# A vision tower's depthwise convolution, moved from VectorE to three diagonal matrix products on TensorE

## The chip, the cores and the metric

The kernel runs on the 8 cores of one Trainium2 chip. Each core does the same program on four of the 32 images, and no core waits for another inside it. The metric is the device time of the slowest core, in microseconds (us). Times of a profiled execution are those of core 5, its slowest.

## What is computed

An image of 64 channels and 64x64 pixels becomes 256 tokens of 64 channels (window attention over 4x4 pixels), then goes through an attention block made of two state-space scans, a forward and a backward one, and then through a mixture of 16 experts. The part that the change touches stands beside the two scans and is added to their output:

```python
y1 = _mh_ssm(inputs, ...)                      # forward scan
y1n = flip(_layernorm(y1, norm_w, norm_b), axis=1)
y2 = _mh_ssm(y1n, ...)                         # backward scan
out = flip(y2, axis=1)
xt = inputs.transpose(0, 2, 1)                 # (batch, 64 channels, tokens)
c = conv_general_dilated(xt, conv_w, window_strides=(1,), padding=[(1, 1)],
                         feature_group_count=64)     # one 3-tap filter per channel
c = gelu(c + conv_b[None, :, None], approximate=False)
return out + c.transpose(0, 2, 1)
```

`inputs` is the layer-normalised token matrix. Each channel has three taps of its own: c[t] = w0 x[t-1] + w1 x[t] + w2 x[t+1], with zeros beyond the ends of a sequence.

## The kernel before

A core holds its four images as 128 partitions (two images of 64 channels, called a half pair) by 512 columns (two such pairs j = 0, 1 of 256 tokens each): `core.x` is the normalised input, `core.h` the sum that the layer adds to. The program has a first stage (attention, up to about 85 us), the tower of four scan runs `RUNS = [("f", 0), ("f", 1), ("b", 0), ("b", 1)]` (forward and backward, pair 0 and 1; from 82 to about 220 us), and the experts (to the end).

A run r has 16 steps, numbered n = 16r + k through the program, each a 128x512 tile; they go in pairs i = 0 to 7. For each pair:

- SyncE's DMA queue spreads the step sizes dt from DRAM into `landing` (`land_dt`), 8 steps deep. The dt of a run are saved to DRAM first (`save_dt`, after the semaphore `dt`), and the queue takes its DMAs in the order in which they are written.
- ScalarE makes the decays, exp(dt A), of the two steps (`decay(r, i)`), into 8 buffers.
- TensorE spreads dt times x of the two steps into the four PSUM banks of `dx_bank` (`spread_dx`); step n waits until the scan of step n - 3 has been counted (`wait_ge(S("scan"), n - 3)`), as it takes the bank of step n - 4. The first four steps of a run take three products each (`psel`), the later ones one (`rsel`).
- VectorE multiplies the pair by B in PSUM (`inject`) and then scans it (`scan`, the instruction TENSOR_TENSOR_SCAN); it needs the decays of both steps. The last two steps of a run are scanned one by one.
- GpSimd multiplies the states by C (`times_c`), and TensorE sums four steps at a time (`sum_states`).

Between those stands what the next run needs: its projections (`project_in`, `project_xi`), the silu and softplus on ScalarE, the dt and dx on GpSimd, and, after a run, `gated` on VectorE, `project_out`, `square`, `variance` and `scale` for the norm ahead of the backward runs.

Nothing is scheduled by a program: each engine's order is written out by hand in `rest()` of `tower_tensor`, `tower_scalar`, `tower_gpsimd` and `tower_vector`, as a loop over runs and pairs. The tables PE_AT, ACT_AT, DVE_AT and POOL_AT say at which pair k of which run a further step is put in. Within a pair, TensorE issues `spread_dx` first, two pairs ahead of the scans: at k = 6 that of the next run's pair 0 and at k = 7 that of its pair 1:

```python
if k + 2 < PAIRS:
    spread_dx(r, k + 2)
elif r < 3:
    spread_dx(r + 1, k + 2 - PAIRS)
```

The convolution is `convolve()` on VectorE, put in at pair 2 of run 0 between `inject(0, 2)` and `scan(0, 4)`: x times the middle tap into `t.conv`, then two instructions that add the neighbours. `gelu()` on ScalarE stands after all decays of run 0, ahead of those of run 1. It loads the gelu table, waits for the convolution, writes `t.conv` in place, and loads the exp table back. GpSimd adds `t.conv` to h in run 1 (`add_conv`). `t.low_bank` is PSUM bank 6; the last use in run 0 is the projection "c" of run 1, which ScalarE has read when `c_out` is 2, and the next is `project_out(0)` in run 1.

All small weights lie side by side in one SBUF tensor `pack` (`PARTS` lists them); its late part, from `f_win` on, comes by one DMA after the pixels.

## Time and profile before

| | us |
|---|---|
| time, median of 3 runs | 282.86 (282.78 to 283.88) |
| the profiled execution: its time | 281.41 |
| the profiled execution: span of its slowest core (5) | 279.3 |
| spans of the eight cores | 274.2 to 279.3 |
| VectorE busy | 208.5 (75%) |
| TensorE busy | 206.1 (74%) |
| GpSimd busy | 164.9 (59%) |
| ScalarE busy | 147.4 (53%) |
| TensorE's granted clock, mean, core 5 | 0.860 |

The span runs from the first to the last instruction of core 5; 2.1 us of the profiled execution's time lie outside it. Busy shares are means over stages with different limits, so they don't say what a microsecond in one place is worth. The granted clock is a share of 2.4 GHz; in the tower it takes two values, 1.0 (2.4 GHz) and 0.5 (1.2 GHz), and a window between the two holds some of each.

### The profile page before, as it was taken

Reading aid. Unit: us, or ns where it says so; the run is one execution under the profiler, and the core shown is the slowest. Engines: PE = TensorE matmul, PEld = TensorE weight load, DVE = VectorE, ACT = ScalarE, POOL = GpSimd, SP = SyncE. Lnnn points to the kernel's source line nnn. Section 1 sums busy time; section 2 is a strip of 40 time slices with the busy share of each in tenths; the row PEclk is TensorE's granted clock in tenths of the full one; section 3 lists DMA queues with packets and bytes.
Section 4 is the critical chain, followed back from the end, with each engine's and each line's share of the span. In section 5 each row is a group of like instructions: output and inputs, shape, how many; then the busy total and the mean of one; then the engine's idle time right before and its main releaser. Section 6 shows DMA issues by size and latency. Waiting matters only on the chain.

```text
span 279.3 us, 2655 instructions; the slowest of 8 cores (274.2 to 279.3 us)
## 1 busy us (share of the span) xinstructions
PE 206.1 (74%) x804; PEld 69.9 (25%) x804; DVE 208.5 (75%) x229; ACT 147.4 (53%) x223; POOL 164.9 (59%) x103
## 2 busy tenths in 40 slices
PE   1899987986667575678468784777163899999992
PEld 1443441232123220123111420112000143333330
DVE  0537699793878999999999898899999148645441
ACT  1475662258824967848743697657500075433330
POOL 0019252406311479965799439999864538787871
PEclk9999999999658959599959797598655699999997
DMA  7999400000199537991199905995005443375500
GB/s 137 340 310 333 162 2 0 1 2 1 49 209 231 130 107 173 199 252 40 39 211 234 214 1 128 190 241 138 0 5 123 179 143 118 116 206 176 170 0 20
DMA packets 12146, 37.23 MB, mean 133 GB/s; under 512 B 1348, under 2 KB 3684, under 8 KB 11876
## 3 DMA queue, kind: packets, MB, share of 16 engines
q1 hardware_dynamic: 12132, 37.06, 50.6%
q8 instruction: 6, 0.10, 0.2%
q14 instruction: 8, 0.07, 0.1%
HBM read 34.11 MB, written 1.38 MB: 127 GB/s over the span
## 4 chain that ended last, share of the span: by engine, by line
DVE 33%; PE 28%; issue 10%; DMA 6%; ACT 5%; POOL 3%; POOLq 1%; DVEq 0%; ACTq 0%
DVE arena L1316 10%; DVE psum L1308 7%; PE psum L932 6%; PE psum L923 6%; DMA arena<-dt_rows 5%; PE psum L924 5%; PE psum L857 3%; PE psum L880 2%; DVE arena L470 2%; DVE arena L478 2%; DVE arena L509 1%; DVE arena L453 1%; DMA dt_rows<-arena 1%; DVE arena L1349 1%; PE psum L873 1%
## 5 line engine op out<-in xcount | busy, mean ns | idle before, releaser
L1246 POOL TENSOR_TENSOR arena<-arena 128x1024 f32<-128x1024 f32 (+1 forms) x36 | 75.8, 2118 | 33.6 <-DVE arena L1316 31.1
L1316 DVE TENSOR_TENSOR_SCAN arena<-arena,psum 128x1024 f32<-128x1024 f32 (+1 forms) x36 | 73.3, 2044 | 3.4 <-DVE psum L1308 1.4
L1125 ACT ACTIVATE arena<-arena,neg_a 128x510 f32<-128x510 f32 x64 | 41.8, 709 | 20.6 <-DMA arena<-dt_rows 20.2
L1265 POOL TENSOR_TENSOR arena<-arena 128x512 f32<-128x512 f32 x32 | 40.6, 1272 | 14.7 <-ACT arena L1156 14.7
L1308 DVE TENSOR_TENSOR psum<-psum,arena 128x1024 f32<-128x1024 f32 x32 | 38.8, 1213 | 3.4 <-PE psum L857 2.7
L1156 ACT ACTIVATE arena<-psum 128x512 f32<-128x512 f32 x32 | 19.0, 598 | 39.4 <-PE psum L924 39.3
L1425 DVE TENSOR_TENSOR arena<-psum,arena 128x512 f32<-128x512 f32 x32 | 21.9, 689 | 20.4 <-POOL arena L1265 19.3
L880 PE MATMUL psum<-arena,pack 128*32 128x512 f32 x128 | 27.5, 810 | 8.8 <-POOL arena L1246 8.7
L861 PE MATMUL psum<-arena,rsel 96*128 96x512 bf16 x48 | 16.8, 436 | 20.4 <-DVE arena L1316 20.4
L923 PE MATMUL psum<-arena 128*128 128x512 f16 x64 | 25.5, 398 | 4.7 <-DVE arena L1316 4.7
L924 PE MATMUL psum<-arena 128*128 128x512 f16 x64 | 25.3, 395 | 0.0
L857 PE MATMUL psum<-arena,psel 128*128 128x512 bf16 x48 | 18.4, 547 | 9.1 <-POOL arena L1037 3.9
L932 PE MATMUL psum<-arena,w 128*64 128x256 f32 x128 | 20.6, 404 | 1.6 <-DVE arena L1425 1.6
L638 PE MATMUL psum<-arena,wv_folded 128*128 128x512 f32 x32 | 17.3, 674 | 0.9 <-DVE cols L412 0.9
L237 POOL TENSOR_TENSOR arena<-arena 128x2048 f32<-128x2048 f32 x1 | 4.6, 4570 | 19.8 <-DMA arena<-in_xin 19.8
L840 PE MATMUL psum<-arena,pack 128*128 128x512 f32 x24 | 14.9, 730 | 1.8 <-ACT arena L1068 1.1
L250 POOL TENSOR_TENSOR arena<-arena 128x1024 f32<-128x1024 f32 x2 | 4.7, 2364 | 18.6 <-ACT arena L318 18.6
L638 PE MATMUL psum<-arena,wk_folded 128*128 128x512 f32 x32 | 15.0, 606 | 0.2 <-DVE arena L453 0.2
L314 ACT ACTIVATE arena<-psum 128x1024 f32<-128x1024 f32 x8 | 8.1, 1017 | 10.5 <-PE psum L638 10.4
L258 POOL TENSOR_TENSOR arena<-arena 128x512 f32<-128x512 f32 x5 | 6.6, 1345 | 11.7 <-DVE arena L470 11.6
L277 ACT ACTIVATE arena<-arena 128x1024 f32<-128x1024 f32 x8 | 8.4, 1051 | 8.0 <-DMA arena<-in_xin 6.7
L861 PEld LDWEIGHTS psum<-arena,rsel 96*128 96x128 bf16 x48 | 3.2, 101 | 35.7 <-DVE arena L1316 28.3
(168 smaller groups left out, 315.4 us busy)
## 6 DMA issues: line engine op xcount, KB each, us to landing
arena<-dt_rows SPq DMA_DIRECT2D x32, 512.0 KB, 7.5
arena<-d_rows SPq DMA_DIRECT2D x14, 512.0 KB, 4.5
arena<-in_xin SPq DMA_DIRECT2D x8, 512.0 KB, 11.3
w_raw<-in_wmoe SPq DMA_DIRECT2D x1, 2048.0 KB, 21.6
arena<-arena SPq DMA_DIRECT2D x12, 128.0 KB, 6.6
pack<-in_params SPq DMA_DIRECT2D x1, 1178.0 KB, 16.9
dt_rows<-arena SPq DMA_DIRECT2D x4, 256.0 KB, 2.0
arena<-d_rows SPq DMA_DIRECT2D x4, 256.0 KB, 3.6
```

What stands on the lines that cost most here:

```text
L638: mm = pe.matmul(dst[:, b * BANK:(b + 1) * BANK], weights, source[:, b * BANK:(b + 1) * BANK], start=True, stop=True)
L857: mm = pe.matmul(wide(t.dx_bank, n, 1), core.psel[:, 128 * k:128 * k + 128], t.parts[part], start=(part == 0), stop=(part == 2))
L880: mm = pe.matmul(t.y_bank[r % 2][32 * m:32 * m + 32, :], p("ysel", 32 * j, 32), wide(t.state, 4 * quad + m, 1), start=False, stop=(j == 3))
L923: pe.matmul(bank[n % len(bank)], t.w_high[:, at:at + HID], t.tokens[j], start=True, stop=False)
L924: pe.matmul(bank[n % len(bank)], t.w_low[:, at:at + HID], t.tokens[j], start=False, stop=True).then_inc(S(name), 1)
L932: mm = pe.matmul(t.y_bank[j][64 * q:64 * q + 64, 0:T], core.w3[:, 64 * e:64 * e + 64], t.hidden[n % HIDDENS][:, q * T:(q + 1) * T], start= ...
L1125: act.activation(by_seq(wide(t.decay, n, 1))[:, :, 1:T], by_seq(wide(t.landing, n, 1))[:, :, 1:T], ACT.Exp, scale=core.neg_a[:, at:at + 1] ...
L1246: pool.tensor_tensor(part, part, t.cm[r % 2].unsqueeze(1).to_broadcast([128, w, WIDE]), ALU.mult).then_inc(S("ch"), w)
L1265: pool.tensor_tensor(part, part, wide(t.landing, n, 1), ALU.mult).then_inc(S("act_d"), 1)
L1308: dve.tensor_tensor(pair, pair, t.bm[r % 2].unsqueeze(1).to_broadcast([128, 2, WIDE]), ALU.mult).then_inc(S("inject"), 2)
L1316: dve.tensor_tensor_scan(wide(t.state, n, w), wide(t.decay, n, w), wide(t.dx_bank, n, w), 0.0, ALU.mult, ALU.add)\
L1425: dve.tensor_tensor(t.hidden[n % HIDDENS], t.h2_bank[n % 4], t.act_h[n % ACTS], ALU.mult).then_inc(S("hidden"), 1)
```

## The change

The three taps become three 128x128 diagonal matrices in `pack` (`conv_w` grows from 3 to 384 columns, so the late part of `pack` grows by 381 columns of 128 partitions, 195 KB). TensorE multiplies x by them into `t.low_bank`, one product of 512 columns and two of 2x255, summed in PSUM. It does so in run 0 at pair 7, behind `spread_dx(1, 1)`. The gelu reads the bank and writes `t.conv`, and `project_out(0)` waits for it, as it takes the same bank. The three VectorE instructions are gone. All operands are f32.

```diff
--- before.py
+++ after.py
@@ -48,7 +48,7 @@
 
 
 PE_AT = [
-    {"skip": 0, "xi": 0, "dtp": 1, "b": 2, "c": 2},
+    {"skip": 0, "xi": 0, "dtp": 1, "b": 2, "c": 2, "conv": 7},
     {"skip": 1, "out": 0, "variance": 0, "xi": 1, "dtp": 2, "b": 3, "c": 3},
     {"skip": 1, "out": 0, "variance": 0, "xi": 1, "dtp": 2, "b": 3, "c": 3},
     {"skip": 1, "out": 0, "centre": 1, "variance": 1, "gate": 2, "turn": 4},
@@ -60,7 +60,7 @@
     {"high_weights": (0, 1, 2, 3), "square": 4, "root": 4},
 ]
 DVE_AT = [
-    {"scale": 1, "conv": 2},
+    {"scale": 1},
     {"gated": 1, "scale": 2},
     {"gated": 1, "scale": 2},
     {"gated": 1, "add": 1, "scale": 3, "logits": 3, "second": 4, "weights": 4, "tokens": 5},
@@ -88,7 +88,7 @@
     PARTS += [(_d + "_win", 512), (_d + "_wx", 384), (_d + "_wo", 128 if _d == "f" else 64), (_d + "_alog", 16), (_d + "_bxi", 1),
               (_d + "_bz", 1), (_d + "_bdt", 1), (_d + "_dtb", 1), (_d + "_bB", 1), (_d + "_bC", 1),
               (_d + "_skip", 128), (_d + "_bo", 1)]
-PARTS += [("norm_w", 1), ("norm_b", 1), ("conv_w", 3), ("conv_b", 1), ("gate", 32), ("gate_b", 16), ("rank", 16)]
+PARTS += [("norm_w", 1), ("norm_b", 1), ("conv_w", 3 * 128), ("conv_b", 1), ("gate", 32), ("gate_b", 16), ("rank", 16)]
 AT, _n = {}, 0
 for _name, _w in PARTS:
     AT[_name] = (_n, _w)
@@ -861,6 +861,15 @@
             pe.matmul(wide(t.dx_bank, n, 1), core.rsel[:, 128 * j:128 * j + 128],
                       t.rows[r % 2][0:96, m * WIDE:(m + 1) * WIDE], start=True, stop=True).then_inc(S("dx_mm"), 1)
 
+    def convolve():
+
+        pe.wait_ge(S("x_ready"), 2)
+        pe.wait_ge(S("c_out"), 2)
+        pe.matmul(t.low_bank, p("conv_w", 128, 128), x, start=True, stop=False)
+        pe.matmul(by_seq(t.low_bank)[:, :, 1:T], p("conv_w", 0, 128), by_seq(x)[:, :, 0:T - 1], start=False, stop=False)
+        pe.matmul(by_seq(t.low_bank)[:, :, 0:T - 1], p("conv_w", 256, 128), by_seq(x)[:, :, 1:T], start=False, stop=True)\
+          .then_inc(S("conv_mm"), 1)
+
     def skip(r):
 
         d, _ = RUNS[r]
@@ -885,6 +894,8 @@
     def project_out(r):
         d, j = RUNS[r]
         pe.wait_ge(S("gated"), r + 1)
+        if r == 0:
+            pe.wait_ge(S("conv_gelu"), 1)
         if r < 3:
             pe.wait_ge(S("c_out"), min(r + 2, 4))
         weights = core.wo_centred[:, :] if d == "f" else p("b_wo")
@@ -966,6 +977,8 @@
                     spread_dx(r, k + 2)
                 elif r < 3:
                     spread_dx(r + 1, k + 2 - PAIRS)
+                if k == at.get("conv"):
+                    convolve()
                 if k == at["skip"]:
                     skip(r)
                 if k in (2, 4, 6):
@@ -1127,8 +1140,8 @@
 
     def gelu():
         act.preload_act_table_set("gelu_and_others")
-        act.wait_ge(S("conv"), 3)
-        act.activation(t.conv, t.conv, ACT.Gelu, bias=p("conv_b")).then_inc(S("conv_gelu"), 1)
+        act.wait_ge(S("conv_mm"), 1)
+        act.activation(t.conv, t.low_bank, ACT.Gelu, bias=p("conv_b")).then_inc(S("conv_gelu"), 1)
         act.preload_act_table_set("natural_log_exp_and_others")
 
     def tokens_high(j):
@@ -1323,18 +1336,6 @@
             dve.wait_ge(S("centred" if r < 3 else "o_mm"), 2 + r if r < 3 else 1)
         dve.tensor_tensor(t.gate, t.y_bank[r % 2], t.zs[r % 2], ALU.mult).then_inc(S("gated"), 1)
 
-    def convolve():
-
-        dve.wait_ge(S("x_ready"), 2)
-        dve.tensor_scalar(t.conv, x, p("conv_w", 1, 1), None, ALU.mult).then_inc(S("conv"), 1)
-        dve.wait_ge(S("conv"), 1)
-        after, before = by_seq(t.conv)[:, :, 1:T], by_seq(t.conv)[:, :, 0:T - 1]
-        dve.scalar_tensor_tensor(after, by_seq(x)[:, :, 0:T - 1], p("conv_w", 0, 1), after, ALU.mult, ALU.add)\
-           .then_inc(S("conv"), 1)
-        dve.wait_ge(S("conv"), 2)
-        dve.scalar_tensor_tensor(before, by_seq(x)[:, :, 1:T], p("conv_w", 2, 1), before, ALU.mult, ALU.add)\
-           .then_inc(S("conv"), 1)
-
     def add_backward(r):
         j = r - 2
         dve.wait_ge(S("o_mm"), j + 1)
@@ -1452,8 +1453,6 @@
                     gated(r - 1)
                 if k == at.get("scale"):
                     scale(r + 1)
-                if k == at.get("conv"):
-                    convolve()
                 if k == at.get("second"):
                     pick_second(0)
                 for piece, w in PIECES:
@@ -1647,7 +1646,7 @@
                    d + "_bo": both(a["out_proj_b"])}
     conv = I["L0_attn_conv_w"].reshape(C, 3)
     pieces |= {"norm_w": both(I["L0_attn_norm_w"]), "norm_b": both(I["L0_attn_norm_b"]),
-               "conv_w": np.concatenate([conv, conv]), "conv_b": both(I["L0_attn_conv_b"]),
+               "conv_w": np.concatenate([np.diag(np.concatenate([conv[:, k]] * 2)) for k in range(3)], 1), "conv_b": both(I["L0_attn_conv_b"]),
                "gate": diag(I["L0_ffn_gate_w"]), "gate_b": np.tile(I["L0_ffn_gate_b"].reshape(1, -1), (128, 1)),
                "rank": np.tile(np.arange(EXPERTS, 0, -1).astype(f32).reshape(1, -1), (128, 1))}
     params = np.concatenate([pieces[name] for name, _ in PARTS], 1).astype(f32)
```

On TensorE, at the end of run 0, the order before was (L857 is `spread_dx` by psel, L880 `sum_states`, L861 `spread_dx` by rsel, L892 `project_out(0)`):

```order
L857 MATMUL psum<-arena,psel 128x512 [waits tower_scan]
L857 MATMUL psum<-arena,psel 128x512 x2
L857 MATMUL psum<-arena,psel 128x512 [waits tower_scan]
L857 MATMUL psum<-arena,psel 128x512 x2
L880 MATMUL psum<-arena,pack 32x512 [waits tower_ch]
L880 MATMUL psum<-arena,pack 32x512
L880 MATMUL psum<-arena,pack 32x512 [waits tower_ch] x2
L861 MATMUL psum<-arena,rsel 128x512 [waits tower_scan,tower_dx_rows]
L861 MATMUL psum<-arena,rsel 128x512 [waits tower_scan]
L892 MATMUL psum<-arena,wo_centred 64x256 [waits tower_c_out,tower_gated]
```

And now, at the same place (L868 to L870 are the convolution, L889 is `sum_states`, L903 `project_out(0)`):

```order
L857 MATMUL psum<-arena,psel 128x512 [waits tower_scan]
L857 MATMUL psum<-arena,psel 128x512 x2
L857 MATMUL psum<-arena,psel 128x512 [waits tower_scan]
L857 MATMUL psum<-arena,psel 128x512 x2
L868 MATMUL psum<-x_norm,pack 128x512 [waits tower_c_out,tower_x_ready]
L869 MATMUL psum<-x_norm,pack 128x2x255
L870 MATMUL psum<-x_norm,pack 128x2x255
L889 MATMUL psum<-arena,pack 32x512 [waits tower_ch]
L889 MATMUL psum<-arena,pack 32x512
L889 MATMUL psum<-arena,pack 32x512 [waits tower_ch] x2
L861 MATMUL psum<-arena,rsel 128x512 [waits tower_scan,tower_dx_rows]
L903 MATMUL psum<-arena,wo_centred 64x256 [waits tower_c_out,tower_conv_gelu,tower_gated]
```

The three products stand behind the six psel products of `spread_dx(1, 1)` and ahead of the last `sum_states` of run 0.

On ScalarE, from the last decays of run 0 (ahead of the table load) to the first of run 1 (behind the second one), the order before was:

```order
L1125 ACTIVATE arena<-arena,neg_a 128x2x255 [waits tower_scan]
L1129 ACT_TABLE_LOAD
L1131 ACTIVATE arena<-arena,pack 128x512 [waits tower_conv]
L1132 ACT_TABLE_LOAD
L1125 ACTIVATE arena<-arena,neg_a 128x2x255 [waits tower_scan,tower_dt_in0]
L1125 ACTIVATE arena<-arena,neg_a 128x2x255 [waits tower_scan]
```

And now:

```order
L1138 ACTIVATE arena<-arena,neg_a 128x2x255 [waits tower_scan]
L1142 ACT_TABLE_LOAD
L1144 ACTIVATE arena<-psum,pack 128x512 [waits tower_conv_mm]
L1145 ACT_TABLE_LOAD
L1138 ACTIVATE arena<-arena,neg_a 128x2x255 [waits tower_scan,tower_dt_in0]
L1138 ACTIVATE arena<-arena,neg_a 128x2x255 [waits tower_scan]
```

The order is the same; the gelu's wait is now for TensorE's products, and the decays of run 1 stand behind it as before.

## Rows read from the trace of the kernel before

**Rows 1.** The page's chain that ended last: shares of the span by engine.

```profile
DVE 33%; PE 28%; issue 10%; DMA 6%; ACT 5%; POOL 3%; POOLq 1%; DVEq 0%; ACTq 0%
```

**Rows 2.** Timeline, VectorE: start us, length us, line, operation, count, idle before.

```profile
94.06 1.74 DVE L1329 TENSOR_SCALAR arena<-x_norm,pack 128x512 f32<-128x512 f32 x1
...
96.62 0.75 DVE L1335 SCALAR_TENSOR_TENSOR arena<-x_norm,pack,arena 128x510 f32<-128x510 f32 x1
97.29 2.28 DVE L1316 TENSOR_TENSOR_SCAN arena<-arena,psum 128x1024 f32<-128x1024 f32 x1
...
111.48 2.29 DVE L1316 TENSOR_TENSOR_SCAN arena<-arena,psum 128x1024 f32<-128x1024 f32 x1
...
115.00 2.33 DVE L1316 TENSOR_TENSOR_SCAN arena<-arena,psum 128x512 f32<-128x512 f32 x2
...
118.66 2.29 DVE L1316 TENSOR_TENSOR_SCAN arena<-arena,psum 128x1024 f32<-128x1024 f32 x1 [0.20 <-PE psum L880]
```

**Rows 3.** Timeline, GpSimd, beside the first instruction of the convolution.

```profile
93.17 2.35 POOL L1246 TENSOR_TENSOR arena<-arena 128x1024 f32<-128x1024 f32 x1 [1.29 <-DVE arena L1316]
```

**Rows 4.** Timeline, ScalarE: decays of run 0, then gelu, then run 1.

```profile
95.76 1.33 ACT L1125 ACTIVATE arena<-arena,neg_a 128x510 f32<-128x510 f32 x2
...
112.48 0.72 ACT L1131 ACTIVATE arena<-arena,pack 128x512 f32<-128x512 f32 x1
113.22 1.28 ACT L1132 ACT_TABLE_LOAD   x1
114.52 2.55 ACT L1125 ACTIVATE arena<-arena,neg_a 128x510 f32<-128x510 f32 x4
...
130.44 1.33 ACT L1125 ACTIVATE arena<-arena,neg_a 128x510 f32<-128x510 f32 x2
```

**Rows 5.** Timeline, TensorE, end of run 0; an f32 product is two records.

```profile
102.45 3.59 PE L840 MATMUL psum<-arena,pack 128*128 128x512 f32 x4
...
113.92 2.72 PE L857 MATMUL psum<-arena,psel 128*128 128x512 bf16 x6 [3.03 <-DVE arena L1316]
116.57 1.94 PE L880 MATMUL psum<-arena,pack 128*32 128x512 f32 x8
118.44 1.91 PE L857 MATMUL psum<-arena,psel 128*128 128x512 bf16 x6
120.28 1.06 PE L880 MATMUL psum<-arena,pack 128*32 128x512 f32 x8
...
122.71 0.65 PE L892 MATMUL psum<-arena,wo_centred 128*64 128x256 f32 x4 [0.83 <-DVE arena L1324]
...
124.91 0.60 PE L861 MATMUL psum<-arena,rsel 96*128 96x512 bf16 x2 [0.27 <-DVE arena L1316]
...
126.41 2.00 PE L832 MATMUL psum<-x_norm,pack 128*128 128x256 f32 x8
...
132.59 1.88 PE L840 MATMUL psum<-arena,pack 128*128 128x512 f32 x4
```

**Rows 6.** Windows of 2 us: busy us of each engine, PEclk, DMA share, GB/s.

```profile
112.00:114.00 2.00, 0.08 (x1) 0.11 (x2) 2.00 (x2) 1.97 (x3) 1.87 (x2) 0.64 1.01 155
...
118.00:120.00 2.00, 2.00 (x10) 0.63 (x6) 1.80 (x2) 1.33 (x2) 0.80 (x1) 0.66 1.03 240
```

**Rows 7.** Timeline, TensorE, later: after idle time, and at the start of run 2.

```profile
140.38 1.04 PE L861 MATMUL psum<-arena,rsel 96*128 96x512 bf16 x2
...
157.59 3.32 PE L832 MATMUL psum<-x_norm,pack 128*128 128x256 f32 x8
```

**Rows 8.** The chain that ended last, in order of time, run 1 to run 2.

```profile
134.19 1.27 POOL arena L1022
...
138.41 6.27 DMA arena<-dt_rows
```

**Rows 9.** Timeline, VectorE, `scale(3)` in run 2.

```profile
157.03 0.48 DVE L1298 SCALAR_TENSOR_TENSOR x_norm<-psum,cols,arena 128x256 f32<-128x256 f32 x1 [1.16 <-ACT arena L1060]
```

**Rows 10.** DMA issues: names, count, KB each, median us to landing.

```profile
pack<-in_params SPq DMA_DIRECT2D x1, 1178.0 KB, 16.9
```

## The prediction, made before the changed kernel ran

> **What bounds the kernel now.** I read the chain that ended last first: VectorE carries 33% of the span and TensorE 28% [rows 1], so neither alone is the bound, and a step's worth has to be read where it stands. Next the timeline of VectorE in run 0. There it is busy without a gap: a product (`inject`) and a scan per pair, one pair in 3.5 us (111.48 to 115.00), the convolution between two of them, and it waits for nothing but 0.20 us ahead of the first scan of run 1 at 118.66 [rows 2]. In this stretch VectorE is the bound, with TensorE close behind it at the change of runs: its psel and `sum_states` products run without a gap from 113.92 to 121.3 [rows 5]. From run 1 the chain leaves by `gated(0)`, `project_out(0)`, which it releases at 122.71, the norm, and `project_in(2)` at 126.41 [rows 5], the silu, the decays at 130.44 [rows 4], GpSimd's add for the dt of run 2 at 134.19, and then the save and the landings of dt [rows 8]. What delays the first scan of run 1 delays that chain.
>
> **What is removed.** The convolution holds VectorE from 94.06 to 97.29, 3.23 us: one instruction of 1.74 and two of 0.75 (one row stands for both) [rows 2]. All of it is on VectorE's full stretch, so the scans behind it can come 3.2 us earlier if nothing else is late. Next late would be ScalarE: the fourth scan would start at about 94.06 + 3.5 = 97.6, and its decays end at 97.09 [rows 4], just in time. The later decays and the GpSimd steps hang on these scans and move with them. So I take the full 3.2 us up to the last scan of run 0, which then ends at 115.00 + 2.33 - 3.23 = 114.1.
>
> The first instruction is dear because it seems to wait. It ends at 95.80, and GpSimd's product beside it ends at 95.52 [rows 3]; all but its last 0.28 us lies under that product. The Trainium skill's page SBUF — State Buffer (the rule on the shared port pair among its engine ports) says that VectorE in a two-port mode and GpSimd lock each other out for a whole instruction; the rows agree. By the estimate of the page VectorE: DVE Perf Modes (errata table, 58 + 512/2 cycles at 0.96 GHz) the instruction alone would be 0.33 us, the saving 1.8 us and the sum below 1.4 us larger. The rows have the wait in them, and I go by them.
>
> **What is added on TensorE.** Three f32 products of 512 columns. Two such cost 1.88 us at 2.4 GHz and 3.59 at 1.2 GHz [rows 5], so three cost 2.8 or 5.4 us. They stand behind `spread_dx(1, 1)`, whose second half may write its bank only after the last scan of run 0. That is what decides the case: x is ready when VectorE starts on the convolution at 94.06 [rows 2], but the products can't start before that scan has ended and the psel products ahead of them are through.
>
> **When they end.** Before, TensorE started this row at 113.92, when the seventh scan was over, and was through the twelve psel products and the sum between them at 118.44 + 1.91 = 120.35, 6.43 us later, starting at half clock, with the full clock back within the window from 118 to 120 [rows 5, 6]. Moved by 3.23 it starts at 110.69 and is through at 117.1. With the clock back by then as before, the convolution ends at 117.1 + 2.8 = 119.9.
>
> **Who waits for that.** ScalarE is queued in order: the gelu waits, and behind it stand the load of the exp table and all decays of run 1. Gelu 0.72, table 1.28, the two decays that the pair needs half of 2.55 (1.3), and some 0.1 of hand-overs [rows 4]: 3.4 us. The first scan of run 1 starts at 119.9 + 3.4 = 123.3. Before it started at 118.66 [rows 2]. So the 3.2 us saved turn into a stall of about 8 us, and the scan comes **4.7 us later** than before. The gelu reads the same 512 columns from PSUM instead of SBUF; I keep its 0.72.
>
> The Trainium skill's page ScalarE: Activation LUTs (What ACT_TABLE_LOAD costs) puts a table switch at 2.66 us, 1.38 of them a drain. Here the load takes 1.28 and the decays start at 114.52, 0.02 after its end [rows 4]. By the page the sum would be 1.4 us larger.
>
> Bounds of this term. If the clock were full over the whole row, the psel of the last step would start at 114.1, take 0.65, and the convolution 2.8: the scan starts at about 121.1, +2.5. If it stayed at half to the end, 110.69 + 2.72 + 1.94 + 2.72 + 5.4 = 123.5, and the scan starts at 126.9, +8.2. [...]
>
> **What comes behind.** While everybody waits for the gelu, TensorE has only the last sum, 1.06 us [rows 5]. Then it is idle until the first scan of run 1 is over, 119.9 + 1.1 = 121.0 to 125.6, and after it has a spread of 0.6, `project_out` and `variance` until the second scan is over at about 129.6. Such stretches cost the clock: with 3.03 us idle before 113.92 the window from 112 to 114 already stands at 0.64 [rows 5, 6]. The skip, spread and `project_in(2)` products that follow are on the chain. At full clock they took 124.91 to 128.41, 3.5 us [rows 5]. At half clock the spread takes 1.04 instead of 0.60 and `project_in` 3.32, with part of it at full clock, instead of 2.00 [rows 5, 7]; all of it would be up to 3.4 us more, none of it 0. I take **+2.0**, nearer to the slow rows, since idleness here is longer than before 113.92. This delay goes by ScalarE's silu and softplus to dt(2) at 134.19 and the landings, which set `scale(3)`: VectorE waits 1.16 us there and has no other slack [rows 8, 9]. VectorE's own share is 1.6 us less, but the landings decide.
>
> **Moves that I cost at nothing.** The late part of `pack` grows by 195 KB on 1178 [rows 10]; it is issued behind the pixels, and its first readers stand later in the attention stage. In proportion to its 16.9 us to landing it would land 2.8 us later, were the transfers the bound there; the DMA engines' 6% of the chain [rows 1] is mostly the landings of dt, so I take none of it. The landing of the fifth pair of run 1 waits for the first decays of run 1, so it is issued 7.5 us later, at 123.2; it is needed at 130.44 + 4.7 = 135.1 [rows 4], 11.9 us on, where the first landing for run 2 took 6.27 [rows 8]. `project_out(0)` gets a wait on the gelu, which is over 6 us earlier. `low_bank` is free since `c_out`.
>
> **The sum.** -3.2 + 7.9 + 2.0 = +6.7 us. On the profiled execution, 281.41 (span 279.3), that is 288.1; it lies 1.45 under the median of the runs, and I add the sum to the median: 282.86 + 6.7 = **289.6 us**, 2.4% slower.
>
> **The rivals.**
> 1. The clock doesn't fall in the stall, or is back before `project_in(2)`: only the first term counts, +3.7 to +5.3, 287.5. For it: between 120.28 and 126.41 TensorE had gaps too, 0.83 us ahead of `project_out(0)`, and took its full-clock 0.60 for the spread [rows 5]. Against: here the gap is 4.6 us, longer than the 3.03 ahead of 113.92. Chance 0.22.
> 2. TensorE is at full clock in the whole row before the convolution: +2.5 us, 285.4. Without the convolution on VectorE the half clock of the row at 102.45 may go, as TensorE waits less ahead of it. Against: the 3.03 us idle ahead of 113.92 stay [rows 5]. Chance 0.07.
> 3. The clock stays low through the convolution and `project_in(2)`, or the table load drains as the page has it: +8.2 and more, 291 to 294. Chance 0.10.
> 4. Faster: the wait is covered. If the convolution's products were through 3.4 us ahead of the first scan of run 1 as moved (118.66 - 3.23 = 115.4), that is by 112.0, the 3.2 us would be kept: 279.6. The order puts them behind a scan that ends at 114.1, so this needs a run-0 path that is not as I read it, such as a semaphore count that lets `spread_dx(1, 1)` go earlier. From 115.3 on for their end it turns to slower than before. Chance 0.04.
> 5. No difference: the delay is taken up later, by a wait that doesn't move with it (landings already on their way, GpSimd's slack). The chain passes without a gap from `gated(0)` to the landings [rows 8], so I see no place. Chance 0.05.
>
> **How the numbers follow.** The forecast, both terms, has 0.52: 5.5 to 8.4 us, 288.3 to 291.3. A measurement of this kernel tells about 0.5% from no change, 1.4 us. Range for 8 in 10: from the lower part of rival 1 to the lower part of rival 3, 286.4 to 292.4. Slower by over 0.5%: 0.52 + 0.22 + 0.07 + 0.10 = 0.91; within: 0.05; faster: 0.04.
>
> **What would show it.** In the profile after: the last scan of run 0 ends 3.2 us earlier beside the start of the tower; TensorE's three x_norm products start only after it, 2.8 us long (5.4: rival 3); ScalarE is idle for some 9 us ahead of the gelu, released by TensorE; VectorE is idle for about 8 us ahead of the first scan of run 1, released by ScalarE's decay. TensorE's granted clock falls to half between 122 and 129 us, and `project_in(2)` takes over 3 us. The distance from that first scan to dt(2) (134.19 - 118.66 = 15.5 us before) grows by about 2 us, and from there to the end (145 us) nothing changes. If VectorE's stall is under 3 us, or the convolution starts before the last scan ended, I am wrong in the main step; if the distance to dt(2) is the same, in the second.

## The result, and the profile after

| | us |
|---|---|
| time before, median of 4 runs | 282.92 (282.78 to 283.88) |
| time changed, median of 4 runs | 287.38 (287.02 to 287.88) |
| ratio, 95% interval | 1.0152 (1.0124 to 1.0179) |
| the changed kernel's profiled execution: time, span of its slowest core (3) | 287.88, 285.8 |

The change costs 4.5 us, 1.5%: the kernel is slower, and the time lies inside the range, 2.2 us below the forecast. The two profiled executions differ by 6.5 us (281.41 and 287.88). That is more than the medians do, since the one of before lies 1.5 us under its median and the one of after 0.5 us over its own. The later runs of the kernel before, 23 to 29 of them beside each group of experiments, have medians from 282.89 to 283.03. In some executions the cores of a die have a lower granted clock and the time is longer; the medians in us take those in, while the ratios, the us worked out from a ratio (0.01 is 2.8 us), the figures of the middle core and the following range leave them out. Single executions of the kernel before reach from 279.9 to 284 us. One profile of this kernel is a draw from 4 us.

The chain that ended last, by engine, of the changed kernel (the page; [rows 1] of before): TensorE now stands first.

```profile
PE 35%; DVE 20%; issue 10%; ACT 7%; DMA 6%; POOL 6%; POOLq 1%; DVEq 0%; ACTq 0%
```

VectorE's timeline, changed kernel, core 3 (start us, length us, line, operation, count, idle before and its releaser), against [rows 2]:

```profile
97.24 2.29 DVE L1329 TENSOR_TENSOR_SCAN arena<-arena,psum 128x1024 f32<-128x1024 f32 x1
...
114.92 2.33 DVE L1329 TENSOR_TENSOR_SCAN arena<-arena,psum 128x512 f32<-128x512 f32 x2
117.17 1.21 DVE L1321 TENSOR_TENSOR psum<-psum,arena 128x1024 f32<-128x1024 f32 x1
125.79 2.29 DVE L1329 TENSOR_TENSOR_SCAN arena<-arena,psum 128x1024 f32<-128x1024 f32 x1 [7.41 <-ACT arena L1138]
```

From 93.70 us on, the scans of run 0 follow each other with only the next product (`inject`, L1321) between them and no idle time. Then VectorE stands still for 7.41 us ahead of the first scan of run 1, and a decay on ScalarE ends that. ScalarE's timeline there, against [rows 4]:

```profile
109.36 2.54 ACT L1138 ACTIVATE arena<-arena,neg_a 128x510 f32<-128x510 f32 x4
...
122.38 0.69 ACT L1144 ACTIVATE arena<-psum,pack 128x512 f32<-128x512 f32 x1 [9.17 <-PE psum L870]
123.08 1.28 ACT L1145 ACT_TABLE_LOAD   x1
124.38 4.99 ACT L1138 ACTIVATE arena<-arena,neg_a 128x510 f32<-128x510 f32 x8
```

The gelu waits 9.17 us for the third product, and the decays of run 1 come behind it, eight in a row. TensorE's timeline, against [rows 5] (L868 to L870 the convolution, L889 `sum_states`, L903 `project_out(0)`, L822 the norm's `variance`, L882 `skip`, L832 `project_in(2)`):

```profile
106.67 0.61 PE L861 MATMUL psum<-arena,rsel 96*128 96x512 bf16 x2 [2.94 <-DVE arena L1329]
...
113.84 2.72 PE L857 MATMUL psum<-arena,psel 128*128 128x512 bf16 x6 [2.60 <-DVE arena L1329]
116.49 1.88 PE L889 MATMUL psum<-arena,pack 128*32 128x512 f32 x8
118.30 1.47 PE L857 MATMUL psum<-arena,psel 128*128 128x512 bf16 x6
119.61 1.02 PE L868 MATMUL psum<-x_norm,pack 128*128 128x512 f32 x2
...
121.32 1.02 PE L870 MATMUL psum<-x_norm,pack 128*128 128x510 f32 x2
122.27 1.06 PE L889 MATMUL psum<-arena,pack 128*32 128x512 f32 x8
128.22 0.85 PE L861 MATMUL psum<-arena,rsel 96*128 96x512 bf16 x2 [4.89 <-DVE arena L1329]
129.84 1.12 PE L903 MATMUL psum<-arena,wo_centred 128*64 128x256 f32 x4 [0.77 <-DVE arena L1337]
131.54 1.22 PE L822 MATMUL psum<-arena,pack 128*128 128x256 f32 x2 [0.57 <-ACT arena L1065]
132.55 1.06 PE L861 MATMUL psum<-arena,rsel 96*128 96x512 bf16 x2
133.41 1.91 PE L882 MATMUL psum<-arena,pack 128*128 128x512 f32 x2
135.11 1.96 PE L832 MATMUL psum<-x_norm,pack 128*128 128x256 f32 x8
```

The convolution stands behind two spreads and a sum, and is over 0.04 us before the gelu starts. Behind it the last sum, and then 4.89 us idle. After that the products that took 0.60 to 0.70 us before take 0.85 to 1.22, and `skip` 1.91 instead of 1.02; only `project_in(2)` is back at its 2.00 of before. The windows say why (2 us each: busy us of PE, PEld, DVE, ACT and POOL, granted clock, DMA share, GB/s; [rows 6] of before):

```profile
116.00:118.00 2.00, 2.00 (x10) 0.20 (x8) 2.00 (x3) 0.00 (x0) 2.00 (x2) 0.50 0.99 231
118.00:120.00 2.00, 2.00 (x11) 0.89 (x8) 0.38 (x1) 0.00 (x0) 1.29 (x2) 0.96 0.73 172
...
126.00:128.00 2.00, 0.00 (x0) 0.00 (x0) 2.00 (x2) 2.00 (x4) 0.00 (x0) 1.00 0.16 45
128.00:130.00 2.00, 1.01 (x4) 0.28 (x6) 2.00 (x4) 1.37 (x3) 1.79 (x1) 0.60 1.01 141
130.00:132.00 2.00, 1.43 (x5) 0.60 (x6) 2.00 (x2) 0.47 (x1) 1.79 (x2) 0.50 0.90 211
132.00:134.00 2.00, 2.00 (x5) 1.02 (x5) 1.44 (x2) 1.15 (x3) 1.87 (x1) 0.50 1.02 279
```

TensorE's clock is at its upper level, 2.4 GHz, from 118 us on through the stall (still 1.00 from 126 to 128 us). It falls to the lower one, 1.2 GHz, in the window from 128 to 130 us, where TensorE starts again after its 4.89 us idle. The chain in order of time then goes on as in [rows 8], by GpSimd's add for the dt of run 2 (here at 142.86 us) and its landings.

VectorE's wait ahead of `scale(3)` in run 2 is still the small one of [rows 9]:

```profile
166.00 0.48 DVE L1311 SCALAR_TENSOR_TENSOR x_norm<-psum,cols,arena 128x256 f32<-128x256 f32 x1 [1.47 <-ACT arena L1073]
```

The table compares the two profiled executions whole: distances from VectorE's and GpSimd's timelines, each the median of the eight cores (us):

| kernel | run 0, first scan to end of last | to the first scan of run 1 | to the add for dt(2) | to the end | span |
|---|---|---|---|---|---|
| before | 30.9 | 1.3 | 15.5 | 141.9 | 277.2 |
| changed | 27.9 | 8.6 | 17.1 | 142.6 | 283.6 |
| difference | -3.0 | +7.3 | +1.6 | +0.8 | +6.5 |

The medians hide one core. From the add to the end the kernel before takes 141.6 to 142.3 us on seven cores and 145.1 on core 5, its slowest. Core 5 alone has `project_in(3)` at the slow 3.32 us of [rows 7]; the seven others have it at 2.0. Windows of the kernel before, core 5 and then core 3:

```profile
155.00:160.00 5.00, 4.57 (x12) 2.86 (x13) 3.84 (x4) 2.78 (x6) 2.40 (x2) 0.69 0.96 207
```

```profile
155.00:160.00 5.00, 3.87 (x14) 2.31 (x14) 4.39 (x4) 3.70 (x6) 2.35 (x1) 1.00 1.02 237
```

In the changed kernel no core has that loss: `project_in(3)` takes 2.0 us on all eight, and the way to the end 142.3 to 143.0.

### The profile page after: what moved, and what is told of

Same layout as the page of the kernel before. It is cut to its first block, busy times and chain, and to the rows that moved or that the text cites. A ratio compares the mean times of both kernels' runs of the same rounds, so it can differ in the third digit from the quotient of the medians.

```text
span 285.8 us, 2665 instructions; the slowest of 8 cores (282.1 to 285.8 us)
## 1 busy us (share of the span) xinstructions
PE 208.3 (73%) x810; PEld 71.7 (25%) x810; DVE 204.5 (72%) x226; ACT 146.9 (51%) x223; POOL 164.9 (58%) x103
## 3 DMA queue, kind: packets, MB, share of 16 engines
HBM read 34.30 MB, written 1.38 MB: 125 GB/s over the span
## 4 chain that ended last, share of the span: by engine, by line
PE 35%; DVE 20%; issue 10%; ACT 7%; DMA 6%; POOL 6%; POOLq 1%; DVEq 0%; ACTq 0%
PE psum L943 6%; PE psum L934 6%; DMA arena<-dt_rows 5%; DVE arena L1329 5%; PE psum L935 4%; PE psum L857 4%; DVE psum L1321 4%; PE psum L638 4%; PE psum L889 3%; ACT arena L1138 2%; DVE arena L470 2%; PE psum L832 2%; POOL arena L1259 2%; DVE arena L478 1%; POOL arena L1035 1%
## 5 line engine op out<-in xcount | busy, mean ns | idle before, releaser
L1321 DVE TENSOR_TENSOR psum<-psum,arena 128x1024 f32<-128x1024 f32 x32 | 38.8, 1213 | 3.0 <-PE psum L857 2.8
L861 PE MATMUL psum<-arena,rsel 96*128 96x512 bf16 x48 | 17.4, 449 | 24.7 <-DVE arena L1329 24.7
L889 PE MATMUL psum<-arena,pack 128*32 128x512 f32 x128 | 26.8, 820 | 8.5 <-POOL arena L1259 8.5
L934 PE MATMUL psum<-arena 128*128 128x512 f16 x64 | 25.2, 394 | 4.7 <-DVE arena L1329 4.7
L935 PE MATMUL psum<-arena 128*128 128x512 f16 x64 | 24.9, 389 | 0.0
L857 PE MATMUL psum<-arena,psel 128*128 128x512 bf16 x48 | 17.4, 524 | 8.4 <-POOL arena L1050 3.6
L638 PE MATMUL psum<-arena,wv_folded 128*128 128x512 f32 x32 | 18.2, 704 | 1.1 <-DMA arena<-in_xin 1.1
L638 PE MATMUL psum<-arena,wk_folded 128*128 128x512 f32 x32 | 16.6, 661 | 0.2 <-DVE arena L453 0.2
L840 PE MATMUL psum<-arena,pack 128*128 128x512 f32 x24 | 13.3, 658 | 1.6 <-ACT arena L1081 1.4
L861 PEld LDWEIGHTS psum<-arena,rsel 96*128 96x128 bf16 x48 | 3.3, 102 | 40.9 <-DVE arena L1329 29.6
```

Of the source, the lines that this page charges most:

```text
L638: mm = pe.matmul(dst[:, b * BANK:(b + 1) * BANK], weights, source[:, b * BANK:(b + 1) * BANK], start=True, stop=True)
L857: mm = pe.matmul(wide(t.dx_bank, n, 1), core.psel[:, 128 * k:128 * k + 128], t.parts[part], start=(part == 0), stop=(part == 2))
L889: mm = pe.matmul(t.y_bank[r % 2][32 * m:32 * m + 32, :], p("ysel", 32 * j, 32), wide(t.state, 4 * quad + m, 1), start=False, stop=(j == 3))
L934: pe.matmul(bank[n % len(bank)], t.w_high[:, at:at + HID], t.tokens[j], start=True, stop=False)
L935: pe.matmul(bank[n % len(bank)], t.w_low[:, at:at + HID], t.tokens[j], start=False, stop=True).then_inc(S(name), 1)
L1321: dve.tensor_tensor(pair, pair, t.bm[r % 2].unsqueeze(1).to_broadcast([128, 2, WIDE]), ALU.mult).then_inc(S("inject"), 2)
```

## The experiments

Each ran beside the kernel before on the same chip; ratios are to that, with 95% intervals. There were three chips: one for experiments 1, 2, 3 and 6, one for 4, 5, 7 and 8, one for 9 to 12. Between two of these groups only the ratios can be compared. "Scan" below is the first scan of run 1, and "distance" the way from it to the add for dt(2), as a median over the cores.

**1. The same products, two pairs earlier, ahead of the spreads of run 1.**

```diff
-    {"skip": 0, "xi": 0, "dtp": 1, "b": 2, "c": 2, "conv": 7},
+    {"skip": 0, "xi": 0, "dtp": 1, "b": 2, "c": 2, "conv": 5},
```

> The changed kernel with the three convolution products two pairs earlier (pair 5 of run 0, behind spread_dx(0, 7), whose scan wait is counted by 12 scans). Queue theory (the loss comes from the gelu's wait, with the decays of run 1 queued behind it on ScalarE): the products are through by 110 to 113 us, about when ScalarE comes to the gelu; ScalarE's wait ahead of the gelu falls from 9.2 us to under 2, VectorE's 7.4 us wait ahead of the first scan of run 1 falls to under 1.5, and the time is 279.5 to 282.0, faster than before. Rival, TensorE's load (the loss comes from 2.8 us more work on TensorE at a full stretch): the psel products are late by what the products take, and the time stays at 285 to 287.

Measured: 280.48 us, ratio 0.9939 (0.9904 to 0.9974), some 6 us (by the ratios) under the changed kernel with every instruction the same. ScalarE's timeline, then VectorE's:

```profile
113.06 0.69 ACT L1144 ACTIVATE arena<-psum,pack 128x512 f32<-128x512 f32 x1 [3.10 <-PE psum L870]
```

```profile
116.47 2.29 DVE L1329 TENSOR_TENSOR_SCAN arena<-arena,psum 128x1024 f32<-128x1024 f32 x1 [0.79 <-ACT arena L1138]
```

The gelu still waits 3.10 us, where under 2 was expected, but of that only 0.79 reaches VectorE. So it is the place of the products that costs most, not the products. The distance is 16.9 us here (16.7 to 16.9 on the eight cores), though there is hardly a stall.

**2. One pair earlier**, behind the first spread of run 1 and ahead of the second.

```diff
-    {"skip": 0, "xi": 0, "dtp": 1, "b": 2, "c": 2, "conv": 7},
+    {"skip": 0, "xi": 0, "dtp": 1, "b": 2, "c": 2, "conv": 6},
```

> The changed kernel with the products one pair earlier (pair 6 of run 0, behind the psel products of spread_dx(1, 0), ahead of those of spread_dx(1, 1)). Queue theory: they are through some 3 us earlier than at pair 7, VectorE's wait ahead of the first scan of run 1 is about 4 us, and the time lies between, 283 to 285.5. TensorE's load: no difference from the changed kernel, 287.

Measured: 284.9 us, ratio 1.0086 (1.0049 to 1.0124). The gelu starts 7.36 us after ScalarE is free. VectorE waits 5.2 us ahead of the scan, more than the 4 expected, and the gap between the runs is 6.3 us, between 2.2 (experiment 1) and 8.6. Both sides of the gap move with the place of the products, as the first term says.

**3. The wait left in place, the queue behind it taken away:** the gelu behind the decays of the second pair of run 1.

```diff
-            if r == 0:
-                gelu()
...
                 decay(r, k)
+                if (r, k) == (1, 1):
+                    gelu()
```

> The changed kernel with the gelu moved on ScalarE behind the decays of the first two pairs of run 1; TensorE is as in the changed kernel. Queue theory: the first scan of run 1 waits for no decay (under 1 us idle), comes about 28.5 us behind the first scan of the tower (36 in the changed kernel, 31.4 before), and the time is 281 to 284, with gated(0) waiting for the last sum of states behind the products. TensorE's load: 286 to 287.

Measured: 284.05 us, ratio 1.0056 (1.0016 to 1.0096), just over the upper edge of what was expected. The scan comes right behind run 0 again (a gap of 1.3 us), so the queue of decays was what carried the wait to VectorE. But the distance is 20.2 us instead of 15.5. VectorE's timeline:

```profile
120.54 0.69 DVE L1337 TENSOR_TENSOR arena<-psum,arena 128x512 f32<-128x512 f32 x1 [1.72 <-PE psum L889]
```

and TensorE's:

```profile
124.49 0.70 PE L822 MATMUL psum<-arena,pack 128*128 128x256 f32 x2 [2.55 <-ACT arena L1065]
...
126.65 3.32 PE L832 MATMUL psum<-x_norm,pack 128*128 128x256 f32 x8
```

`gated(0)` waits 1.72 us for the last sum, which stands behind the convolution; the square of the norm stands behind gelu, table load and four decays, so that `variance` waits 2.55; and `project_in(2)` runs at the lower clock. A late product put behind one queue is late for the next.

**4. The three products alone**, at pair 7, into the same bank and read by nobody, with the convolution still on VectorE.

```diff
+    def unread():
...
+        pe.matmul(t.low_bank, p("center"), x, start=True, stop=False)
...
+                if (r, k) == (0, 7):
+                    unread()
```

> The kernel before, its convolution on VectorE and its gelu untouched, with three unread f32 products of the same shapes on TensorE at pair 7 of run 0 (weights from another matrix of pack). It prices TensorE's work without the gelu's wait. Queue theory: the first scan of run 1 comes as before (31.4 us behind the first scan of the tower); only gated(0) waits for the last sum of states behind the products, about 2 us, so 283.5 to 285.2. TensorE's load: the whole loss and more, as nothing is saved on VectorE: 287 or over.

Measured: 284.38 us, ratio 1.0088 (1.0048 to 1.0127): +2.5 us by the ratio (1.4 to 3.6), 1.5 by the medians, with nobody waiting for their result. VectorE's timeline:

```profile
126.05 0.69 DVE L1334 TENSOR_TENSOR arena<-psum,arena 128x512 f32<-128x512 f32 x1 [1.79 <-PE psum L888]
```

The products are 2.7 us of work ahead of the last sum, and `gated(0)` waits 1.79 us for that sum. The prediction didn't have this price.

**5. The VectorE part alone:** the three instructions are left out and the gelu reads x, so the output lacks the taps.

```diff
-        act.wait_ge(S("conv"), 3)
-        act.activation(t.conv, t.conv, ACT.Gelu, bias=p("conv_b")).then_inc(S("conv_gelu"), 1)
+        act.wait_ge(S("x_ready"), 2)
+        act.activation(t.conv, x, ACT.Gelu, bias=p("conv_b")).then_inc(S("conv_gelu"), 1)
...
-    {"scale": 1, "conv": 2},
+    {"scale": 1},
```

> The kernel before without the convolution: the gelu reads x itself, so the output lacks the three taps. It bounds what taking the three VectorE instructions away can bring. If VectorE bounds the stretch: the last scan of run 0 and the first of run 1 come 3.0 to 3.3 us earlier and the time is 279.0 to 280.5. Rival, the landings of dt or TensorE's psel products are as late: under 1.5 us of it arrive, 281.5 or more.

Measured: 280.28 us, ratio 0.9945 (0.9908 to 0.9982): -1.6 us by the ratio (-2.6 to -0.5), -2.6 by the medians. Less than the 3.0 us that VectorE saves in run 0 reaches the end. Two cores of its profiled execution, TensorE's timeline behind `project_out(0)`. Core 0, whose distance is 15.5 us:

```profile
122.13 1.02 PE L873 MATMUL psum<-arena,pack 128*128 128x512 f32 x2
123.19 1.99 PE L832 MATMUL psum<-x_norm,pack 128*128 128x256 f32 x8
```

Core 7, whose distance is 16.9 us:

```profile
121.98 1.90 PE L873 MATMUL psum<-arena,pack 128*128 128x512 f32 x2
123.67 2.75 PE L832 MATMUL psum<-x_norm,pack 128*128 128x256 f32 x8
```

Nothing waits for a convolution here, and still half the cores have a distance longer by 1.4 us, with their products at the lower clock, in the place where the prediction has its second term.

**6. TensorE kept at work in the stall:** five unread f32 products of 512 columns behind the last sum.

```diff
                 sum_states(r - 1, 3, 3, 3)
+            if r == 1:
...
+                for _ in range(5):
+                    pe.matmul(t.high_bank, p("center"), x, start=True, stop=True)
```

> The changed kernel with five unread f32 products of 512 columns on TensorE in the stall, ahead of spread_dx(1, 2). If the second term is the clock: the granted clock stays at 1.0 between the convolution and project_in(2), project_in(2) takes 2.0 us, the distance from the first scan of run 1 to dt(2) falls from 17.1 back to 15.5 us, and the time is 285.5 to 286.3. Rival: that distance grew for another reason (landings, ScalarE); it stays at 17.1 and the time at 287.4 or more.

Measured: 287.62 us, ratio 1.0181 (1.013 to 1.0232), distance 16.9. The filler runs where TensorE was idle, and the clock stays up until 131 us, but then it falls all the same. TensorE's timeline:

```profile
122.58 4.56 PE L979 MATMUL psum<-x_norm,pack 128*128 128x512 f32 x10
...
129.17 0.65 PE L903 MATMUL psum<-arena,wo_centred 128*64 128x256 f32 x4 [1.03 <-DVE arena L1342]
130.39 0.70 PE L822 MATMUL psum<-arena,pack 128*128 128x256 f32 x2 [0.57 <-ACT arena L1070]
...
132.14 1.91 PE L882 MATMUL psum<-arena,pack 128*128 128x512 f32 x2
133.84 2.40 PE L832 MATMUL psum<-x_norm,pack 128*128 128x256 f32 x8
```

and its windows:

```profile
128.00:130.00 2.00, 0.79 (x5) 0.20 (x4) 2.00 (x3) 0.82 (x3) 2.00 (x2) 1.00 0.88 193
130.00:132.00 2.00, 1.34 (x4) 0.70 (x5) 2.00 (x2) 1.16 (x4) 1.66 (x2) 0.86 1.05 266
132.00:134.00 2.00, 2.00 (x4) 0.88 (x4) 2.00 (x3) 1.26 (x1) 1.80 (x1) 0.50 1.00 289
```

So the expectation missed, and the trial was not a test of what the clock costs: behind the stall TensorE has gaps of about 1 us between short products, and those were left as they were.

**7. The wider `pack` alone**, 195 KB more, read by nobody.

```diff
-... ("conv_w", 3), ...
+... ("conv_w", 3 * 128), ...
```

> The kernel before with 381 more columns in pack, which nobody reads (195 KB more in the DMA behind the pixels). My reading: no difference, 282.5 to 283.5, and its profile shows how much the stages of the kernel before vary from one execution to the next. Rival: the start of the tower is late by the extra transfer, 0.6 to 2.8 us, 283.7 or more.

Measured: 282.14 us, ratio 0.9979 (0.9939 to 1.0019): no difference. Its first scan of run 0 starts at 87.7 us (median of the cores), before at 87.3. From the page, against [rows 10]:

```profile
pack<-in_params SPq DMA_DIRECT2D x1, 1368.5 KB, 17.7
```

**8. The gaps filled too:** experiment 6 and three more unread products, around `project_out(0)` and behind `variance`.

```diff
+                if (r, k) == (1, 0):
+                    pe.matmul(t.high_bank, p("center"), x, start=True, stop=True)
                 if k == at.get("out"):
                     project_out(r - 1)
+                if (r, k) == (1, 0):
+                    pe.matmul(t.y_bank[0][:, 0:T], p("center"), half(x, 1), start=True, stop=True)
...
                     variance(r + 1)
+                if (r, k) == (1, 0):
+                    pe.matmul(t.y_bank[0][:, 0:T], p("center"), half(x, 1), start=True, stop=True)
```

> The changed kernel with unread f32 products both in the stall (five, as tried already, which left the clock at half during project_in(2)) and in the waits behind it: one of 512 columns ahead of project_out(0), one of 256 behind it and one of 256 behind variance(2). If the clock is the second term: it stays at 1.0 up to project_in(2), the distance from the first scan of run 1 to dt(2) is 15.5 us instead of 17.1, and the time is 285.3 to 286.5. Rival (the distance has another cause): the clock stays up and the distance at 17 us, 287.4.

Measured: 287.38 us, ratio 1.0166 (1.0109 to 1.0223). TensorE's timeline, core 0:

```profile
132.43 1.02 PE L882 MATMUL psum<-arena,pack 128*128 128x512 f32 x2
133.49 1.99 PE L832 MATMUL psum<-x_norm,pack 128*128 128x256 f32 x8
```

and its windows, with a later one:

```profile
130.00:132.00 2.00, 2.00 (x11) 0.99 (x8) 2.00 (x2) 0.72 (x2) 1.73 (x2) 1.00 0.92 256
...
160.00:165.00 5.00, 3.51 (x11) 1.68 (x8) 4.46 (x4) 3.77 (x6) 2.47 (x2) 0.75 1.04 233
```

The clock stays up and the distance is 15.5 us on all eight cores: the 1.6 us are the clock's. But the time of the slowest core doesn't fall. In this profile a later distance grows: from the scan of pair 2 of run 2 to the add for dt(3), 8.7 us against 7.8 in the changed kernel. In the window of 160 to 165 us this core has 0.75 of the clock, where the changed kernel's core 3 has 1.00. Run 3's scans take 36.3 us against 35.7, but they take 36.3 in experiment 12 too, which is the changed kernel itself. And the profiled execution is not typical. Take the middle core of an execution, the median of its eight spans. It is 284.2 us in this one and 281.8 to 283.3 in the four others, median 282.2 of all five, which is 4.9 us over that of the kernel before. In the changed kernel the middle core lies 6.4 us (first runs) and 6.0 us (experiment 12) over it. So most of the 1.6 us is won on the middle core, as far as five executions can tell, and the slowest core doesn't show it.

**9. A bank that is free earlier:** the products into `t.y_bank[1]`, unused from the silu of z in run 0 to `skip(1)`, at pair 3 of run 0. `skip(1)` takes the wait on the gelu that `project_out(0)` had.

```diff
-    {"skip": 0, "xi": 0, "dtp": 1, "b": 2, "c": 2, "conv": 7},
+    {"skip": 0, "xi": 0, "dtp": 1, "b": 2, "c": 2, "conv": 3},
...
-        pe.wait_ge(S("c_out"), 2)
-        pe.matmul(t.low_bank, p("conv_w", 128, 128), x, start=True, stop=False)
+        pe.wait_ge(S("z"), 1)
+        pe.matmul(t.y_bank[1], p("conv_w", 128, 128), x, start=True, stop=False)
...
```

> The changed kernel with the products at pair 3 of run 0, into the PSUM bank of z, which is free from silu(z) of run 0 to skip(1); skip(1) waits for the gelu instead of project_out(0). TensorE was idle there for 2.94 us in the changed kernel (103.7 to 106.7), as long as the products take. Queue theory: ScalarE doesn't wait ahead of the gelu, VectorE doesn't wait ahead of the first scan of run 1, which comes 28.5 us behind the first scan of the tower; the time is that of the kernel without a convolution, 279.3 to 281. TensorE's load: 285 or more.

Measured: 280.13 us, ratio 0.9927 (0.9887 to 0.9966), -2.1 us by the ratio (-3.2 to -1.0). This can't be told from experiments 1, 5 and 10. TensorE's timeline:

```profile
102.65 1.02 PE L868 MATMUL psum<-x_norm,pack 128*128 128x512 f32 x2
...
104.36 1.02 PE L870 MATMUL psum<-x_norm,pack 128*128 128x510 f32 x2
105.75 0.61 PE L861 MATMUL psum<-arena,rsel 96*128 96x512 bf16 x2 [0.37 <-DVE arena L1328]
```

ScalarE's and VectorE's:

```profile
112.32 0.69 ACT L1143 ACTIVATE arena<-psum,pack 128x512 f32<-128x512 f32 x1
```

```profile
117.66 2.29 DVE L1328 TENSOR_TENSOR_SCAN arena<-arena,psum 128x1024 f32<-128x1024 f32 x1 [0.20 <-PE psum L890]
```

The products fill a wait of 2.94 us for the scan that TensorE has in the changed kernel in the same place (its row at 106.67), and leave 0.37 of it. The gelu waits for nothing, and the scan starts 0.20 us behind its releaser, as before the change.

**10. The same, one pair later.**

```diff
-    {"skip": 0, "xi": 0, "dtp": 1, "b": 2, "c": 2, "conv": 3},
+    {"skip": 0, "xi": 0, "dtp": 1, "b": 2, "c": 2, "conv": 4},
```

> The same with the products at pair 4, where TensorE was idle for 1.2 to 2.6 us. Queue theory: no wait of ScalarE either, as the products are through by 109 us; 279.3 to 281.5. TensorE's load: 285 or more.

Measured: 280.22 us, ratio 0.9893 (0.9849 to 0.9937). Its distance is 16.9 us, that of experiment 9 15.5 (16.9 on two of its cores), and their times are 0.1 us apart; the middle cores are at 275.4 and 274.9.

**11. The changed kernel without the gelu's wait:** the gelu reads x, so the output lacks the taps, and the products stay where they are.

```diff
-        act.wait_ge(S("conv_mm"), 1)
-        act.activation(t.conv, t.low_bank, ACT.Gelu, bias=p("conv_b")).then_inc(S("conv_gelu"), 1)
+        act.wait_ge(S("x_ready"), 2)
+        act.activation(t.conv, x, ACT.Gelu, bias=p("conv_b")).then_inc(S("conv_gelu"), 1)
```

> The changed kernel, its products at pair 7 and its order kept, but the gelu reads x instead of the products' bank and waits for nothing, so the output lacks the three taps. Queue theory: the first scan of run 1 comes about 28.5 us behind the first scan of the tower; what is left is gated(0) behind the products, as with the products alone (1.5 us), less the 2.6 us of the three VectorE instructions: 281 to 282.8. TensorE's load: 286 to 287.5, as in the changed kernel.

Measured: 281.24 us, ratio 0.995 (0.9914 to 0.9986). VectorE's timeline:

```profile
120.52 0.69 DVE L1337 TENSOR_TENSOR arena<-psum,arena 128x512 f32<-128x512 f32 x1 [1.79 <-PE psum L889]
```

The gap between the runs is back at 1.3 us; `gated(0)` waits 1.79 us for the sum behind the products, as in experiment 4, and the distance is 17.1.

**12. The changed kernel again**, beside experiments 9 to 11.

> The changed kernel once more, beside the three others, for its own scatter and a second profile: 286.8 to 288; in the profile the first scan of run 1 36 us behind the first scan of the tower, and dt(2) 17 us behind that.

Measured: 286.7 us, ratio 1.0141 (1.0105 to 1.0178).

## Why the prediction was right, and where it missed

**The main step held.** The prediction said that the gelu's wait would turn the VectorE time saved into a stall ahead of run 1. By experiments 11 and 12, beside each other, the wait costs 286.7 - 281.2 = 5.5 us, 5.4 by the ratios. Experiments 1 and 2 move it by moving the products, and experiment 3 by moving the queue behind it.

**The saving.** Predicted 3.2 us, all of it on VectorE's path; the table of distances has 3.0. Less of it arrives in time: 1.6 us (0.5 to 2.6) by the ratio of experiment 5.

**The row ahead of the products, their end and the gelu.** Predicted: 6.4 us for the spreads and the sum, starting at the lower clock and with the upper one back on the way, 2.8 for the convolution, 3.4 from its end to the scan. Measured on core 3: the row ends at 118.30 + 1.47 = 119.77, so it takes 119.77 - 113.84 = 5.9, the convolution ends 2.6 later, and then 125.79 - 122.38 = 3.4. The stall was put at 7.9 and is 7.3 longer than the gap of before; the scan was put 4.7 us later and is 4.2. The bounds of +3.7 to +5.3 on the first term, in rival 1 and in the forecast, are shown by no run; the runs show the 4.2, with the upper clock from 118 us on. Rival 2 (the upper clock in the whole row) is out, since the windows are at 0.50 up to 118 us. Rival 3 is out too: the products take 1.02 each, and the decays start 0.02 us behind the table load (123.08 + 1.28, 124.38), as before the change. The Trainium skill's page ScalarE: Activation LUTs (What ACT_TABLE_LOAD costs) adds a drain of 1.38 us to every switch; the rows leave no room for it here.

**One reading of the chain was off.** The prediction has it go from `gated(0)` by `project_out(0)` and the norm to `project_in(2)`. The chain of the kernel before goes from the second scan of run 1 (122.57) by the spread of 124.91 and `skip` to `project_in(2)` at 126.41. Both ways start from the first scan of run 1, so the sum doesn't change.

**The second term is the step that was mis-sized.** The prediction put +2.0 us on the lower clock ahead of dt(2). The profiles show +1.6 there, inside its bounds, and experiment 8 shows that the clock is the cause. Which products slow down was wrong: `project_in(2)` was to take over 3 us and takes 1.96, and the loss lies in the short products and `skip` ahead of it. That the kernel before is free of this loss was wrong too. Its profiled execution has the short distance of 15.5 us on all eight cores, but with no stall to speak of experiment 7, whose time is that of before, has 16.9 on two cores, experiment 5 on four, and experiment 1 16.7 to 16.9 on all.

**The larger miss is what the sum was added to.** The sum follows the path of one core, and it was added to the time of the slowest of eight. The middle core (the median of the eight spans, and then of the executions) is later by nearly the whole 6.7 us that was forecast, the slowest is not (us, against the kernel before):

| | slowest core, by the ratio | middle core |
|---|---|---|
| changed, first runs | +4.3 | +6.4 |
| changed again, experiment 12 | +4.0 | +6.0 |
| filled, experiment 8 | +4.7 | +4.9 |
| products alone, experiment 4 | +2.5 | +2.9 |
| no convolution, experiment 5 | -1.6 | -2.3 |
| gelu without its wait, experiment 11 | -1.4 | -0.9 |
| free bank, experiment 9 | -2.1 | -2.1 |

(The +6.4 is against the middle core of the one execution of before on record for that chip, 277.2; the others are against some 17 to 26 executions with medians of 277.0 to 277.3.) In the kernel before the slowest core lies 2.9 to 3.9 us above the middle one, in the changed kernel 1.6 to 1.7. The profile of before shows one such core: core 5, with `project_in(3)` at the lower clock. The prediction took its 145 us from dt(2) to the end as what every core has, and said that nothing would change there. The middle cores agree, at +0.8 us in the first profile and +0.7 in that of experiment 12, but the slowest core of the changed kernel has 143.0. So the result came out at rival 1's 287.5, though rival 1's reason is false: the clock does fall.

**A term was missing.** The products' own work on TensorE, ahead of the last sum, costs 2.5 us (1.4 to 3.6) by experiment 4. The prediction had it only as the cause of the wait. In the changed kernel it is hidden under the stall, since `gated(0)` there waits for the scan. Once the wait is gone it shows again: `gated(0)` waits for the last sum for 1.72 us in experiment 3 and 1.79 in experiment 11. What it costs there is not shown, as experiments 11 and 5 have ratios of 0.995 and 0.9945.

**Do the parts add up?** Not exactly. Experiment 4 (+2.5) and experiment 5 (-1.6) make +0.9 together, but experiment 11, which has both changes in it, has -1.4 (-2.4 to -0.4). The distance is 17.4 us in experiment 4, 17.1 in experiment 11 and already 16.9 on half the cores of experiment 5, so the two delays seem to overlap in one place; that is argued, not shown.

**Costed at nothing, rightly:** the wider `pack` (experiment 7, landing 0.8 us later than in [rows 10] and not felt), `project_out(0)`'s wait on the gelu, and the landing for the fifth pair of run 1.

**What stays open.** Why the slowest core of the kernel before lies so far above its middle one, and whether that is the lower clock at `project_in(3)` in other executions than the profiled one, since a timed run leaves no timeline; how often the kernel before runs at the lower clock ahead of dt(2); and with both, why single executions of before lie 4 us apart.

## What to carry to other kernels

Moving work from a full engine to a less busy one pays only if the result is ready when its reader comes to it: look at what stands ahead of the new producer in its own queue, and at what stands behind the reader's wait in the reader's. Here the same move costs 4.3 us with the products behind a spread that waits for the last scan, and gains 2.1 us (1.0 to 3.2) with them in a wait of 2.9 us that TensorE had four pairs earlier, into a PSUM bank that was free there. Where the metric is the slowest of several cores, compare the middle core as well: a sum read from one core's timeline forecasts that one, and the slowest core of the kernel before may carry a loss of its own that the change takes away or leaves. And a second execution should show that the kernel before doesn't already have the clock loss that is charged to the change.

## What the runs showed of the hardware

Keeping TensorE at work through its idle time doesn't by itself keep the clock up. In experiment 6 the windows are at 1.00 up to 130 us and at 0.50 from 132 to 134, after products of 0.65 and 0.70 us with gaps of 1.03 and 0.57 us between them; with three more products in those gaps (experiment 8) the windows stay at 1.00 from 120 to 140 us. That wins 1.1 to 1.5 us on the middle core (4.9 over the kernel before, against 6.0 and 6.4), by five executions, and nothing on the slowest.

The eight cores of one execution, with the same program, don't lose the clock in the same places. In the profile of before, seven cores have 1.00 from 155 to 160 us and one has 0.69; in that of experiment 5 four cores have the distance of 15.5 us and four 16.9.
